# Eight moves of q and k per block in place of sixteen, and the score maxima of two heads in two row tiles

## The edit

The moves of a split block are made of whole heads (64 rows) in place of halves (32 rows): 8 transfers a block in place of 16. The four of them that read only the high part (those of q into both places and of k into `k_twice`) wait for the high part alone. So that whole heads lie together, the weights and the sine table keep the order of the inputs, and ScalarE turns a projection by four copies of 32 rows in place of two of 64. A "max" task no longer multiplies high and low parts of q with high parts of k over 128 rows; it takes the high parts alone, 64 rows a head, head 0 in the upper row tile of the array and head 1 in the lower one, and adds the causal mask in two halves in the same way. ScalarE makes the two small tables for it once. "rowsum" on DVE has one more wait. The order of tasks in `PLAN` is new.

```diff
@@ -57,22 +57,20 @@

 PLAN = [

-    [("max 2 0 0", ""), ("shift 1", ""), ("max 2 0 1, max 2 0 2", "rowsum"), ("max 2 2 0, outproj", "max 2 1 0")],
-
-    [("proj 3 0", "split 3 0"), ("rowsum", "max 2 1 1"), ("", "proj 3 1, split 3 1"), ("", ""),
-     ("max 2 2 1", "max 2 1 2, out_weights, max 2 2 2, max 2 3 0"), ("max 2 3 2, max 2 3 1", ""),
-     ("colmax 2", "shift 2"), ("max 3 1 1, outproj", "")],
-
-    [("max 3 0 0", ""), ("max 3 0 2", "weights 0, max 3 0 1"), ("max 3 0 3", "rowsum"),
-     ("max 3 1 3, outproj", "max 3 2 1"), ("max 3 2 0", "max 3 3 2"),
-     ("max 3 1 0, max 3 3 1, max 3 3 0", "max 3 2 3, max 3 1 2"), ("max 3 2 2", "max 3 3 3"), ("colmax 3", ""),
-     ("", ""), ("proj 0 0, shift 3", ""), ("", "proj 0 1"), ("", "")],
-
-    [("", ""), ("split 0 0", "proj 1 0, split 0 1"), ("rowsum", "split 1 0"), ("outproj", "proj 1 1"), ("", ""),
-     ("split 1 1", ""), ("max 0 0 0", "max 0 3 0, max 0 1 0"), ("proj 2 0", "split 2 0"), ("", ""),
-     ("max 0 2 0, proj 2 1", "colmax 0, split 2 1"), ("", "max 1 3 0"), ("", "max 1 0 1"),
-     ("", "max 1 3 1, max 1 1 0"), ("", "max 1 2 1"), ("max 1 1 1", ""),
-     ("shift 0, max 1 0 0", "max 1 2 0, colmax 1")],
+    [("shift 1, max 2 0 2", "max 2 1 0"), ("max 2 0 0", "max 2 2 0"), ("", "max 2 0 1"), ("rowsum", "outproj")],
+
+    [("proj 3 0", "split 3 0, proj 3 1"), ("rowsum, split 3 1", ""), ("", "max 2 1 1"), ("", "max 2 3 2"),
+     ("max 2 2 2", ""), ("max 2 3 1, max 2 2 1", "max 3 3 3"), ("", "max 2 3 0, out_weights"),
+     ("max 2 1 2", "colmax 2, shift 2, max 3 0 3, outproj")],
+
+    [("rowsum, max 3 1 1, weights 0", "max 3 0 0"), ("", "max 3 0 1"), ("", "max 3 1 0"),
+     ("max 3 1 2, max 3 0 2", ""), ("max 3 3 2", "outproj"), ("max 3 3 1", "max 3 2 0"), ("max 3 2 1", "max 3 3 0"),
+     ("", "max 3 1 3"), ("max 3 2 3, proj 0 0", ""), ("max 3 2 2", ""), ("colmax 3", "shift 3"), ("", "")],
+
+    [("proj 0 1", ""), ("split 0 0, split 0 1, rowsum", ""), ("outproj", "proj 1 0"), ("", "split 1 0"),
+     ("proj 1 1, split 1 1", ""), ("", "max 0 0 0"), ("max 0 1 0", "max 0 3 0"), ("proj 2 0", ""), ("", ""),
+     ("split 2 0, proj 2 1, split 2 1", ""), ("max 1 3 0", ""), ("", "max 1 0 0"), ("", "max 0 2 0, max 1 0 1"),
+     ("", "colmax 0, max 1 1 0, max 1 1 1"), ("shift 0, max 1 2 0", ""), ("max 1 2 1", "max 1 3 1, colmax 1")],
 ]


@@ -270,6 +268,8 @@
         ident = sb("ident", [P, P])
         ident_bf = sb("ident_bf", [P, P], BF16)
         causal_bf = sb("causal_bf", [P, P], BF16)
+        half_ident = sb("half_ident", [P, 2, P], BF16)
+        half_causal = sb("half_causal", [P, 2, P], BF16)
         causalT_bf = sb("causalT_bf", [P, P], BF16)
         ones_col = sb("ones_col", [P, 1])
         zero_col = sb("zero_col", [P, 1])
@@ -377,8 +377,8 @@
              "max_ready", "shift_mm", "shift_ready", "scores_ready", "exp_done", "pv_done", "acc_done", "o_ready",
              "rowsum_mm", "rinv_ready", "out_added", "w_out_ready", "turned_ready", "cos_part", "sin_part", "roped", "hi_ready"])
         qk_ready = [sem(f"qk_ready{b}") for b in range(NC)]
-        QK_DMAS = 16
-        WQK_DMAS = 8
+        QK_DMAS = 8
+        WQK_DMAS = 2
         x_tok = x_in.rearrange("b (i p) d -> p (b i) d", p=P)
         out_tok = out.rearrange("b (i p) d -> p (b i) d", p=P)

@@ -393,13 +393,8 @@
             sp.dma_start(ctrl_sb[:, :], controller.rearrange("d e s -> d (e s)")).then_inc(consts_loaded, 16)
             sp.dma_start(bias_nat[:, :], bias.rearrange("e s f -> e (s f)")).then_inc(consts_loaded, 16)

-            for to in range(4):
-                h, part = to % 2, to // 2
-                rows, of = slice(32 * to, 32 * to + 32), slice(64 * h + 32 * part, 64 * h + 32 * part + 32)
-                sp.dma_start(wq_nat[rows, :, :], wq.rearrange("(a p) d -> p a d", p=P)[of, :, :]
-                             ).then_inc(attn_w_loaded, 16)
-                sp.dma_start(wk_nat[rows, :, :], w_k_up.rearrange("(a p) l -> p a l", p=P)[of, :, :]
-                             ).then_inc(attn_w_loaded, 16)
+            sp.dma_start(wq_nat[:, :, :], wq.rearrange("(a p) d -> p a d", p=P)).then_inc(attn_w_loaded, 16)
+            sp.dma_start(wk_nat[:, :, :], w_k_up.rearrange("(a p) l -> p a l", p=P)).then_inc(attn_w_loaded, 16)
             sp.dma_start(wv_nat[:, :, :], w_v_up.rearrange("(a p) l -> p a l", p=P)).then_inc(attn_w_loaded, 16)
             sp.dma_start(wo_nat[:, :, :], wo.rearrange("d (a q) -> d a q", q=P)).then_inc(attn_w_loaded, 16)
             sp.dma_start(wd_nat[:, :], w_kv_down).then_inc(attn_w_loaded, 16)
@@ -417,33 +412,28 @@
             for b in range(NC):
                 cols = slice(512 * b, 512 * b + 512)
                 sp.dma_start(cos_sb[:, cols], rope_cos[:, cols]).then_inc(rope_loaded[b], 16)
-                for to in range(4):
-                    of = 32 * (2 * (to % 2) + to // 2)
-                    sp.dma_start(sin_sb[32 * to:32 * to + 32, cols], rope_sin[of:of + 32, cols]
-                                 ).then_inc(rope_loaded[b], 16)
+                sp.dma_start(sin_sb[:, cols], rope_sin[:, cols]).then_inc(rope_loaded[b], 16)

             def move_split(blk, pair):

                 cols = slice(512 * blk, 512 * blk + 512)
                 for kind in range(2):
                     at, p = proj_of(blk, kind, pair)
+                    sp.wait_ge(hi_ready, 8 * pair + 2 * blk + kind + 1)
+                    if kind == 0:
+
+                        wait(sp, scores_ready, 2 * (STEPS * pair - 16 + 4 * (blk + 1)))
+                    rows = [slice(64 * h, 64 * h + 64) for h in range(2)]
+                    for h in range(2):
+                        h_part = hi[rows[h], blk % 2, kind, :]
+                        to, of = ((q_sides[rows[h], :, h, cols], h_part.unsqueeze(1).broadcast_to([64, 2, 512]))
+                                  if kind == 0 else (k_twice[rows[1 - h], h, cols], h_part))
+                        sp.dma_start(to.bitcast(F32), of.bitcast(F32)).then_inc(qk_ready[blk], 16)
                     sp.wait_ge(duo_free[duo_turn(at, p)], same_duo_before(at, p) + 1)
-                    if kind == 0:
-
-                        wait(sp, scores_ready, 2 * (STEPS * pair - 16 + 4 * (blk + 1)))
                     for h in range(2):
-                        other = 64 - 64 * h
-                        for part in range(2):
-                            of = slice(64 * part + 32 * h, 64 * part + 32 * h + 32)
-                            to = slice(64 * h + 32 * part, 64 * h + 32 * part + 32)
-                            across = slice(other + 32 * part, other + 32 * part + 32)
-                            h_part, l_part = hi[of, blk % 2, kind, :], lo[of, blk % 2, kind, :]
-                            places = ([(q_sides[to, :, h, cols], h_part.unsqueeze(1).broadcast_to([32, 2, 512])),
-                                       (q_split[across, h, cols], l_part)] if kind == 0 else
-                                      [(k_sides[to, :, h, cols], parts[of, blk % 2, kind, :, :]),
-                                       (k_twice[across, h, cols], h_part)])
-                            for at_, of_ in places:
-                                sp.dma_start(at_.bitcast(F32), of_.bitcast(F32)).then_inc(qk_ready[blk], 16)
+                        to, of = ((q_split[rows[1 - h], h, cols], lo[rows[h], blk % 2, kind, :]) if kind == 0 else
+                                  (k_sides[rows[h], :, h, cols], parts[rows[h], blk % 2, kind, :, :]))
+                        sp.dma_start(to.bitcast(F32), of.bitcast(F32)).then_inc(qk_ready[blk], 16)

             def pair_moves(p, last):
                 move_split(3, p)
@@ -772,15 +762,22 @@

                     _, blk, tt, c = t
                     pe.wait_ge(qk_ready[blk], 16 * QK_DMAS * (pair + 1))
+                    if isinstance(p, int) and p < 0 and (blk, tt, c) == (0, 0, 0):
+                        pe.wait_ge(halves_ready, 8)
                     q0 = 512 * blk + P * tt
                     n = 512 if c < blk else P * (tt + 1)
                     bank = own_duo(at, p)
-                    for h in range(2):
-                        last = nc.tensor.matmul(psum[:, bank + 1 - h, 0:n], q_split[:, h, q0:q0 + P],
-                                                k_twice[:, h, 512 * c:512 * c + n], start=True, stop=c < blk)
-                        if c == blk:
-                            last = nc.tensor.matmul(psum[:, bank + 1 - h, n - P:n], ident_bf[:, :], causal_bf[:, :],
-                                                    start=False, stop=True)
+                    heads = [slice(64 * h, 64 * h + 64) for h in range(2)]
+                    for h, rows in enumerate(heads):
+                        last = nc.tensor.matmul(psum[:, bank + 1 - h, 0:n], q_split[rows, h, q0:q0 + P],
+                                                k_twice[rows, h, 512 * c:512 * c + n], start=True, stop=c < blk,
+                                                tile_position=(64 * h, 0))
```

(58 more changed lines are left out.)

## The program it belongs to

```python
# H = 16 heads, D = 64, S = 2048, latent 64
x = x + 0.5 * _L0_ffn_ref(_layernorm(x), ...)
x = x + _L0_attn_ref(_layernorm(x), wq, w_kv_down, w_k_up, w_v_up, wo)
x = x + 0.5 * _L0_ffn_ref(_layernorm(x), ...)

# _L0_attn_ref
q = jnp.einsum('bsd,qd->bsq', x, wq)            # per head [S, 64]
k = jnp.einsum('bsl,ql->bsq', kv_latent, w_k_up)
v = jnp.einsum('bsl,ql->bsq', kv_latent, w_v_up)
q = q * cos + _rotate_half(q) * sin
k = k * cos + _rotate_half(k) * sin
scores = jnp.einsum('bhsd,bhtd->bhst', q, k) / jnp.sqrt(D)
probs = jax.nn.softmax(scores + causal, axis=-1)
out = jnp.einsum('bhst,bhtd->bhsd', probs, v)   # then the output projection wo
```

## Baseline

| what | before |
|---|---|
| median of three executions | 1213.8 us |
| the profiled execution's own time | 1222.77 us |
| its span | 1220.8 us |
| TensorE (PE) busy | 1086.3 us (89%) |
| VectorE (DVE) busy | 777.6 us (64%) |
| ScalarE (ACT) busy | 538.6 us (44%) |
| GpSimd (POOL) busy | 639.9 us (52%) |
| PE busy between 120 and 1092 us, the attention | 900.80 of 972 us |
| one pair of heads (560 to 684 us): PE, DVE, ACT, POOL busy | 115.89, 79.50, 53.56, 73.04 of 124 us |
| mean granted TensorE clock | 0.942 of full speed |
| chain that ended last | PE 68%, DVE 12%, SPq 8%, ACT 5%, issue 4%, DMA 3% |

### Profiler output for the unedited kernel

One profiled execution on the slowest core, in us unless ns is written; L12 is line 12 of the kernel. 1 busy time (PEld: TensorE's weight loads), 2 busy tenths in 40 slices (PEclk: granted clock), 3 DMA queues, 4 the chain that ended last, 5 costly groups with the idle time before them and its releaser, 6 DMA issues.

```text
span 1220.8 us, 18986 instructions
## 1 busy us (share of the span) xinstructions
PE 1086.3 (89%) x6334; PEld 668.1 (55%) x6334; DVE 777.6 (64%) x1251; ACT 538.6 (44%) x1026; POOL 639.9 (52%) x339
## 2 busy tenths in 40 slices
PE   4786699899989999899989998999899989998857
PEld 3575455556555655466536654665466555555436
DVE  8568576556755676567555756476647664774575
ACT  3643244443354435343444454344434444335644
POOL 3312146564566456645664566455754666465720
PEclk9795599998998999999999999999989999998999
DMA  7023320242024101411041204220422033200211
GB/s 228 2 70 75 81 52 1 56 100 52 1 53 99 39 18 31 110 30 35 12 111 32 52 0 103 51 52 0 100 55 52 0 80 75 52 1 1 94 46 35
DMA packets 44522, 65.21 MB, mean 53 GB/s; under 512 B 11104, under 2 KB 16448, under 8 KB 44224
## 3 DMA queue, kind: packets, MB, share of 16 engines
q1 hardware_dynamic: 44480, 64.65, 21.9%
HBM read 13.24 MB, written 1.05 MB: 12 GB/s over the span
## 4 chain that ended last, share of the span: by engine, by line
PE 68%; DVE 12%; SPq 8%; ACT 5%; issue 4%; DMA 3%; POOL 1%; ACTq 0%; DVEq 0%; POOLq 0%
PE psum L835 17%; PE psum L779 11%; PE psum L852 10%; PE psum L854 8%; SPq L446 8%; PE psum L818 5%; DVE row_max L1343 4%; PE psum L769 3%; PE psum L805 3%; PE psum L708 2%; DMA k_sides<-parts 2%; PE psum L858 1%; PE psum L782 1%; ACT probs L1116 1%; PE psum L791 1%
## 5 line engine op out<-in xcount | busy, mean ns | idle before, releaser
L556 POOL TENSOR_TENSOR rowacc<-probs,rowacc 128x1024 f32<-128x1024 f32 (+3 forms) x264 | 521.4, 1975 | 253.8 <-ACT probs L1116 245.1
L1116 ACT ACTIVATE probs<-psum 128x512 f32<-128x512 f32 (+3 forms) x640 | 314.8, 530 | 484.4 <-PE psum L854 309.6
L1343 DVE TENSOR_REDUCE row_max<-psum 128x2 f32<-128x1024 f32 (+3 forms) x320 | 330.5, 1062 | 200.8 <-PE psum L782 103.0
L835 PE MATMUL psum<-probs,latent 128*64 128x512 f32 (+3 forms) x1280 | 278.8, 557 | 0.0
L852 PE MATMUL psum<-q_sides,k_sides 128*128 128x512 f32 (+3 forms) x640 | 264.9, 414 | 14.1 <-ACT probs L1116 12.9
L779 PE MATMUL psum<-k_sides,q_sides 128*128 128x512 f32 (+3 forms) x640 | 221.5, 428 | 54.6 <-DMA k_sides<-parts 33.0
L854 PE MATMUL psum<-q_sides,k_sides 128*128 128x512 f32 (+3 forms) x640 | 237.2, 371 | 0.0
L779 PEld LDWEIGHTS psum<-k_sides,q_sides 128*128 128x128 f32 x640 | 115.9, 201 | 124.7 <-issue 71.4
L852 PEld LDWEIGHTS psum<-q_sides,k_sides 128*128 128x128 f32 x640 | 124.1, 194 | 106.2 <-issue 46.4
L835 PEld LDWEIGHTS psum<-probs,latent 128*64 128x64 f32 x1280 | 79.9, 140 | 124.5 <-issue 99.9
L854 PEld LDWEIGHTS psum<-q_sides,k_sides 128*128 128x128 f32 x640 | 123.4, 193 | 13.5 <-issue 0.7
(11 more groups left out here) (110 smaller groups left out, 1001.6 us busy)
## 6 DMA issues: line engine op xcount, KB each, us to landing
q_sides<-parts SPq DMA_DIRECT2D x128, 128.0 KB, 2.4
k_sides<-parts SPq DMA_DIRECT2D x128, 128.0 KB, 2.4
q_sides<-parts SPq DMA_DIRECT2D x128, 64.0 KB, 2.0
k_sides<-parts SPq DMA_DIRECT2D x128, 64.0 KB, 2.0
f_sb<-in_L_ffn_f_dram SPq DMA_DIRECT2D x2, 2048.0 KB, 8.9
x_sb<-in_L_attn_x_dram SPq DMA_DIRECT2D x4, 256.0 KB, 3.7
cos_sb<-in_rope_cos_dram SPq DMA_DIRECT2D x4, 256.0 KB, 3.1
sin_sb<-in_rope_sin_dram SPq DMA_DIRECT2D x16, 64.0 KB, 2.8
```

What stands on the lines that cost most here:

```text
L556: nc.gpsimd.tensor_tensor(acc, slot[:, :, q0:512], before, ALU.add).then_inc(acc_done, 1)
L835: last = nc.tensor.matmul(psum[64 * h:64 * h + 64, 6, q0:512], latent[:, i, :], probs[:, (UNIT_START[b] + i) % 4, h, q0:512], start=i == 0 ...
L1116: nc.scalar.activation(probs[:, (UNIT_START[b] + i) % 4, h, q0:512], psum[:, h, q0:512], ACT.Exp, scale=DH ** -0.5).then_inc(exp_done, 1)
L1343: nc.vector.reduce_max(row_max[:, :, tt, blk % 2, c:c + 1], psum[:, 2 + 2 * turn:4 + 2 * turn, 0:n], AX_X).then_inc(duo_free[turn], 1)
```

## Measured

Faster: a run takes 5.7% less time than it did.

The kernel after takes 1146.9 us (median of four, 1137.8 to 1149.8) against 1213.2 us before: ratio 0.943, 95% interval 0.937 to 0.949. It is faster by about 66 us, and inside the forecast range of 1120 to 1195 us. The profiled execution took 1137.8 us with a span of 1135.4 us; TensorE is busy in 1029.2 us of it (91%), at a mean granted clock of 0.956.

The account below looks back on a forecast made before the run. The prediction took TensorE to bound the attention. From 1213.8 us it took off 50 for maxima and 25 for moves and added 22 for copies, giving 1161; it predicted 1160 us, range 1120 to 1195.

Parts of the forecast that it names:

- TensorE bounds the attention: In the attention of the kernel before, TensorE was said to be the limit, busy in 900.80 of 972 us.
- A maximum takes 0.29 us in two tiles, 50 us in all, and none of it is hidden: TensorE's maxima: two matmuls of 0.46 us were to take 0.29, saving 6.3 us a pair, 50 us in eight pairs.
- Halving the moves gives 25 us of the 33: Queue between split and maximum: fewer moves, started earlier, were to cut 25 us of TensorE's 33.0 us wait.
- ScalarE's copies cost a third of their 71 us: Four copies instead of two in each of 64 projections: 71 us more busy time on ScalarE, 22 us counted as cost.
- The order: New order of tasks in `PLAN`: the prediction's sum held no time for it.
- The way that was named to a slower time: Row tiles not overlapping, copies and two-bank reductions costing their full 71 us against 25 saved: 1260 us; chance of slower 0.07.

## Review

### Why the time was forecast rightly, and the terms of the sum were not

The prediction was 1160 us: 50 us less for the maxima in row tiles, 25 us less for shorter waits of TensorE for moved k, 22 us more for ScalarE's two more copies a projection, and no term for the new order. The kernel took 1146.9 us (ratio 0.943, 0.937 to 0.949). That the total came out is luck, as two errors cancelled: the row tiles gave 17 us in place of 50, and moves, copies and order together gave 52 us (1163.5 us with full-width maxima, against 1215.6 beside it) in place of 3.

Three parts were run in all eight combinations: the eight moves of whole heads with the four copies that they need, the row tiles, and the order of tasks. The table has the ratio to the kernel before (in brackets the wait of TensorE for moved k in us and the mean granted clock, both of the profiled execution, which for the kernel after was the fastest of its four). DVE's one more wait is in all but the two kernels with the old moves and the old order:

| | old moves | eight moves, four copies |
|---|---|---|
| old order, full-width maxima | 1 (33.0; 0.942) | 1.013 (none; 0.938) |
| old order, row tiles | 1.015 (33.9; 0.906) | 1.024 (none; 0.905) |
| new order, full-width maxima | 1.006 (77.7; 0.940) | 0.957 (16.2; 0.956) |
| new order, row tiles | 1.001 (80.1; 0.923) | 0.943 (16.7; 0.956) |

**The main cause is the eight moves, and the new order is what makes them pay.** The eight moves take the wait of TensorE for moved k away. With them and with the old two copies, in the old order and with full-width maxima, the kernel took 1167.7 us: 47 us less than the 1214.7 us of before beside it. But these moves need four copies of 32 rows on ScalarE, and in the old order the two more copies cost 68 us (1235.6 against 1167.7 us). In the profiled executions, 61 us apart, TensorE's wait for exponentials went from 12.9 to 29.3 us and its waits for DVE's split parts from 17.5 to 43.4, since the copies stand ahead of an exponential that the scores need. That is 42 us. The rest is busy time, 19.5 us more for the same instructions (1091.4 against 1071.9 us), at a granted clock of 0.938 against 0.952. In the new order the copies cost next to nothing: the kernel after with two copies took 1143.5 us, 3 us less than with four. And the new order alone is no gain (1224.9 us): it lets the first maxima follow too closely for sixteen moves, and the wait for moved k rises from 33.0 to 77.7 us.

Not separated are the two halves of the moves, that they are fewer and that those of the high parts start earlier. The kernels with two copies also compute with other rows than they should; that this leaves their time alone is assumed, not shown.

- *TensorE bounds the attention.* Held: busy 91% of the span after, and 69% of the chain.
- *A maximum takes 0.29 us in two tiles, 50 us in all, and none of it is hidden.* This step failed. Two tiles take 0.42 us for one maximum, and each full-width matmul beside them about 0.1 us more, so one maximum between scores costs 1.09 us with its neighbours where it had cost 0.95. Only a run gains: two maxima in a row take 0.70 us in place of 1.15. The forecast took its ratio from the output projection in two row tiles, 0.068 us a piece, against transposes at 0.11. But a full-width score matmul of 512 columns takes 0.23 us, 0.06 for each 128 columns, so against scores that row promised nothing. By the starts, and against the same kernel with full-width maxima, TensorE spends 66 us less on the maxima's score matmuls and 42 us more on what stands around them. That kernel took 1163.5 us (ratio 0.952 to 0.962, against 0.937 to 0.949), so the row tiles are worth 17 us. Put alone on the kernel before they cost 1.5% (1237.8 us). "Not hidden" was read from TensorE's busy share, and took the clock as given. In the old order row tiles brought the granted clock down, from 0.98 to 0.85 in 70 us with the same 68.2 us busy, and the untouched products with the values rose from 278.8 to 299.4 us. An estimate: over the whole span 0.942 and 0.906 are some 142 and 233 us at the lower of the two levels, and 91 us more at half the clock lose about 45 us, more than the 24 us that the tiles save TensorE where the clock stays.
- *Halving the moves gives 25 us of the 33.* The mechanism was right, and the term too small for the moves in themselves: 47 us with the copies left out. Of them 33 us are the wait, which went altogether, and the rest is TensorE's busy time, 14.4 us less for the same instructions (1071.9 against 1086.3 us) at a mean granted clock of 0.952 against 0.942. In the kernel after, whose order brings the maxima closer to the moves, 16.7 of the 33.0 us of wait are left.
- *ScalarE's copies cost a third of their 71 us.* The size was wrong, and so was the idea of one price: with two copies in place of four the kernel took 3 us less in the new order and 68 us less in the old one.
- *The order* had no term. It was read as a list of changed places, where its effect is to make the others pay: with the moves and the row tiles there, the old order takes 1246.4 us, 100 more.

The way that was named to a slower time, row tiles that do not overlap together with fully exposed copies (1260 us), did not come about: with both heads in one tile a maximum takes 0.66 us in place of 0.42 and the kernel took 1276.5 us, so in the change they do overlap, and its copies cost next to nothing.

The Trainium skill, "TensorEngine Tiling (Array Packing)", section "Theoretical Speedup", has a contraction of 64 or less gain up to 2x. The traces agree with it only as a bound: two maxima in a row take 0.70 us in place of 1.15 (1.6x), and a single one between scores gains nothing once the matmuls beside it are counted.

### What to carry to other kernels

A change that shortens a transfer is to be priced with the work that it brings: here the eight moves gained 47 us, their two more copies took 68 us of that back in the old order, and a new order gave it back. The same copies, on an engine that is busy half of the time, cost 3 us or nearly their whole 70, depending on whether something urgent stands behind them in program order. In the rows at full clock row tiles pay in runs and not for a single pair between full-width matmuls. But that alone did not decide: the old order has more of its 320 maxima in runs than the new one (182 against 134), and there the tiles lost time. So their gain has to be checked against the granted clock.

### What the runs showed of the hardware

- TensorE's granted clock fell without more idle time. Between 640 and 710 us it was busy 68.21 us before and 68.19 us with row tiles alone, at 0.98 and 0.85 of the clock; over the whole span it was 0.942 and 0.906. With both heads in one row tile it was 0.910 at 91% busy. In the new order with eight moves row tiles nearly left it: 0.946 to 0.956 in four executions, against 0.953 to 0.962 with full-width maxima; with the old moves in the new order it was 0.923 with tiles and 0.940 without. Which property of the 64-row matmuls brings it down is not settled. The Trainium skill, "TensorE: Matmul & The Clock Gate", section "Part 1: The HAM clock gate", has the gate go by how busy TensorE was, between 1.2 and 2.4 GHz. The traces agree on the two levels: with row tiles alone TensorE was granted 1.00 between 649 and 661 us and 0.50 between 676 and 679. But it was busy all the time in both stretches, so busy time as the profile counts it does not tell which is granted.
- The four executions of the kernel after spread by 12 us, in step with the clock: 1137.8 us at 0.956, 1144.7 at 0.952, 1149.1 at 0.948 and 1149.8 at 0.946.
- Two matmuls of 64 rows in the same row tile are slower than two of 128 rows: between two score matmuls such a pair takes 0.66 us, a full-width one 0.46, and one in two row tiles 0.42. The kernels took 1276.5, 1163.5 and 1146.9 us.
- A full-width matmul ahead of or behind a pair in row tiles takes 0.33 to 0.34 us to the next start, in place of 0.23 to 0.26 beside a full-width pair.
- ScalarE's copy from PSUM to PSUM took 552 ns for 32 rows and 558 ns for 64, both of 512 columns, so halving the rows doubled its time (71.4 and 141.4 us in all).
- Whole heads took longer to land: 3.6 to 3.7 us (median) from issue to landing for 256 KB and 2.9 to 3.6 us for 128 KB, in place of 2.4 us for 128 KB and 2.0 for 64 KB with half heads. So the queue gains less from half as many issues than their number says.
